# Expert products of a mixture-of-experts layer in plain fp32, with deeper buffers

## The chip, the cores and the metric

The kernel runs on one core of a Trainium2 chip. The metric is the device time of one execution in microseconds (us); the time shown for a kernel is the median of its runs. The engines are TensorE (PE in the profile, PEld for its weight loads), VectorE (DVE), ScalarE (ACT), GpSimd (POOL) and SyncE (SP, which here only issues DMAs). GpSimd also issues DMAs: the indirect ones, whose row numbers lie in SBUF.

## The reference

A transformer block with modulation (adaLN): layer norm, causal attention with 16 heads, a second layer norm, and a mixture of experts. The change touches the routed experts alone. For them the reference computes, per expert e of 64, with `buf[e]` the rows of up to 96 tokens that chose e:

```python
h = jax.nn.silu(jnp.einsum('ech,ehf->ecf', buf, w_gate)) * jnp.einsum('ech,ehf->ecf', buf, w_up)
out = jnp.einsum('ecf,efh->ech', h, w_down)
gathered = out[se, jnp.minimum(pos, CAP - 1)] * valid.astype(x.dtype)[:, None]
w = topk_w.reshape(-1)[order].astype(x.dtype)[:, None]
return jax.ops.segment_sum(gathered * w, tok, num_segments=Tn)
```

The sum goes, times the modulation row gb, on top of x, the attention and the shared expert. Here H = 512, F = 192, a slot table of CAP = 96 rows per expert, and 4 batches of 1024 tokens. All data is fp32.

## The kernel before, in words

The program is written by hand, engine by engine, with semaphores. Four batches run one after the other (attention, router, shared expert; the rows without routed experts go to `out` in DRAM, and the normed rows with the router's dense weights to a table `htab`). After the last batch the token lists of the experts are merged on VectorE, and then comes the stage that the change touches: 64 experts one after the other, from about 1605 us of the profile to the end.

Per expert e, with r its buffer number:

- **GpSimd** gathers the 96 rows by an indirect DMA (`gather`, L767) into one of 8 buffers `gath`, and at the end adds the 96 weighted rows to `out` by an indirect accumulating DMA (`scatter`, L775). Its order is scatter(e), gather(e + 8). scatter(e) waits for ye(e) and for the landing of scatter(e - 1) (semaphore `sc`): two experts may hold the same token, so the additions follow each other.
- **SyncE** loads the weights: `weg` (gate and up, 768 KB, L464) and `wed` (down, 384 KB, L469), 4 buffers each, in the order down(e), gate/up(e + 1). Gate/up weights wait for `wgl`, down weights for `dne`.
- **TensorE** turns the rows (`turn_x`, L1640, into PSUM pB), multiplies gate and up (`gate_up`, through the helper `split_mm`, L1427, into pA), multiplies down (`down`, L1656, into pC, plain fp32 with two products), looks up gb for each slot by a one-hot product (L1661, pD) and turns the hidden rows (`turn_h`, L1668). Its order is gate_up(e), turn_x(e + 1), down(e - 1), turn_h(e).
- **ScalarE** takes the tanh of the gate (L898), copies turned rows (`xcopy`, L872, the high part `gt[0]`), hidden rows (`htcopy`, L885) and gb (`gbcopy`, L879) out of PSUM, and rounds the gate/up weights to their high part (`weights_high`, L892).
- **VectorE** copies the one-hot columns (`ohcopy`, L1347), forms the hidden rows (`gated`, L1353 and L1356), takes the low part of the rows (`rows_low`, L1371) and of the weights (`weights_low`, L1376), and multiplies the down products with the token's weight and gb into one of 2 buffers `ye` (`weighted`, L1364). weighted(e) waits for the landing of scatter(e - 2), which last read the buffer.

High and low part: a value is written as hi + lo, with hi rounded to the format float32r in which TensorE takes one pass over a product, and `split_mm` adds three products for each of the 4 tiles of 128 rows of H: hi*hi, lo*hi and hi*lo, 12 matmuls of 384 columns per expert.

```python
terms = [(k, a, b) for k in range(n) for a, b in ((0, 0), (1, 0), (0, 1))]
```

What sets the order is the program text of each engine and the semaphores; nothing is planned or reordered. Before the first expert VectorE waits for `g12` (one-hot rows and parts of gb, 15 small DMAs, L653 and L655), and all its work on the experts stands behind that wait.

Of the kernel before, what the change touches and what calls it, by code (L numbers as in the profile page):

```python
# [87 lines left out]
def beside(n):  # L88
# [131 lines left out]
    "we3": "",  # L220
    "wd0": "down weights, by buffer",
    "wd1": "",
    "wd2": "",
    "wd3": "",
    "ga0": "an expert's rows gathered, by buffer",
# [10 lines left out]
    "gtl": "their low part",  # L236
    "wgh": "high part of gate/up weights",
    "wgl": "their low part",
# [15 lines left out]
def build(nc, x, wqkvo, bq, bk, bv, bo, gate_w, bias, w_gu, w_dn, ws_gu, ws_dn, c_t, wmod, out):  # L254
# [10 lines left out]
    with ctx:  # L265
# [126 lines left out]
        NW = 4  # L392
        NGA = 8
        weg = [at(f"weg{n}", 6 * KiB * n, [P, KT, 2 * F]) for n in range(NW)]
        wed = [at(f"wed{n}", 24 * KiB + 4 * KiB * n, [FH + 1, 2, D]) for n in range(NW)]
        gath = [at(f"gath{n}", 145 * KiB + 2304 * n, [CAP, HW]) for n in range(NGA)]

        gt = [[at(f"gt{n}_{m}", (58, 118)[n] * KiB + 1536 * m, [P, KT, CAP], F32R) for m in range(2)] for n in range(2)]
        wgs = [[at(f"wgs{n}_{m}", (120 + 12 * n + 6 * m + 1) * KiB, [P, KT, 2 * F], F32R) for m in range(2)] for n in range(2)]
        the = [at(f"the{n}", 62 * KiB + 768 * n, [CAP, F]) for n in range(2)]  # L400
        hae = [at(f"hae{n}", 64 * KiB + 768 * n, [CAP, F]) for n in range(2)]
        hhe = [at(f"hhe{n}", 66 * KiB + 768 * n, [CAP, F]) for n in range(2)]
        hte = [at(f"hte{n}", 68 * KiB + 768 * n, [FH + 1, 2, CAP]) for n in range(2)]
        gbs = [at(f"gbs{n}", 70 * KiB + 2048 * n, [CAP, D]) for n in range(2)]
        ye = [at(f"ye{n}", 74 * KiB + 2048 * n, [CAP, D]) for n in range(2)]
        ohc = [at(f"ohc{n}", 79 * KiB + 256 * n, [3 * B, CAP], BF16) for n in range(2)]
        idu = at("idu", 80 * KiB, [CAP, E], U32)
        oh = at("oh", 81 * KiB, [3 * B, E * CAP], BF16)
        gb12 = at("gb12", 94 * KiB, [3 * B, D], BF16)
        fz = at("fz", 103 * KiB, [E, CAP])  # L410
        idf = at("idf", 104 * KiB, [E, CAP])
        oge = at("oge", 105 * KiB, [E, CAP])
        ohb = [at(f"ohb{n}", 106 * KiB + 256 * n, [E, CAP], BF16) for n in range(B)]
        gbr = at("gbr", 108 * KiB, [B, D])
        gbp = [at(f"gbp{n}", 110 * KiB + 1024 * n, [B, D], BF16) for n in range(3)]
        gbq = [at(f"gbq{n}", 114 * KiB + 2048 * n, [B, D]) for n in range(2)]
# [9 lines left out]
        s_we, s_wd = ([s[f"{x}{n}"] for n in range(NW)] for x in ("we", "wd"))  # L426
        s_ga = [s[f"ga{n}"] for n in range(NGA)]
# [55 lines left out]
        def _(sp):  # L483
# [172 lines left out]
            load_down(sp, NW - 1, NW - 1, False)  # L656
            load_gate_up(sp, NW, 0, True)

            with sp.Fori(0, (E - NW) // NW - 1) as k:
# [10 lines left out]
        def _(pool):  # L670
# [91 lines left out]
            def gather(e):  # L762

                if e >= NGA:
                    pool.wait_ge(s["ye"], e - (NGA - 1))
                pool.sem_inc(s["pas"], 1)
                pool.indirect_dma_start(gath[e % NGA][:, :], None, htab,  # L767
                                        bass.IndirectOffsetOnAxis(ap=idu[:, e:e + 1], axis=0)).then_inc(s_ga[e % NGA], 16)

            def scatter(e):  # L770
                pool.wait_ge(s["ye"], e + 1)
                if e:
                    pool.wait_ge(s["sc"], e * 16)
                pool.sem_inc(s["pas"], 1)
                pool.indirect_dma_start(out, bass.IndirectOffsetOnAxis(ap=idu[:, e:e + 1], axis=0), ye[e % 2][:, :], None,  # L775
                                        compute_op=ALU.add).then_inc(s["sc"], 16)
# [6 lines left out]
            for e in range(NGA):  # L783
                gather(e)
            for e in range(E):
                scatter(e)
                if e + NGA < E:
                    gather(e + NGA)
# [4 lines left out]
        def _(act):  # L793
# [76 lines left out]
            def xcopy(e, r):  # L870
                act.wait_ge(s["xte"], e + 1)
                act.activation(gt[0][r % 2][:, :, :], pB[:, r % 2, 0:KT * CAP].rearrange("p (k q) -> p k q", k=KT),  # L872
# [15 lines left out]
            def weights_high(e, r, uses):  # L888
                act.wait_ge(s_we[r % 4], uses)
                if r >= 2:  # L890
                    act.wait_ge(s["gue"], e - 1)
                act.activation(wgs[0][r % 2][:, :, :], weg[r % 4][:, :, :], ACT.Copy).then_inc(s["wgh"], 1)  # L892

# [8 lines left out]
            weights_high(0, 0, 16)  # L902
            xcopy(0, 0)
            weights_high(1, 1, 16)
            slot(0, 0, True, True)
            weights_high(2, 2, 16)
            htcopy(0, 0, True)
            slot(1, 1, True, True)
            weights_high(3, 3, 16)
            gbcopy(0, 0, True)  # L910
            htcopy(1, 1, True)
            slot(2, 2, True)
            weights_high(4, 4, 32)
            gbcopy(1, 1, True)
            htcopy(2, 2, False)
            with act.Fori(0, (E - NW) // NW - 1) as k:
                for r in range(NW):
                    e = k * NW + (r + 3)
                    slot(e, r + 3, True)
                    weights_high(k * NW + (r + 5), r + 5, k * 16 + 16 * ((r + 5) // 4 + 1))  # L920
                    gbcopy(k * NW + (r + 2), r + 2, False)
                    htcopy(e, r + 3, False)
            for e in range(E - NW - 1, E):
                slot(e, e, e + 1 < E)
                if e + 2 < E:
                    weights_high(e + 2, e + 2, 16 * ((e + 2) // 4 + 1))
# [6 lines left out]
        def _(dve):  # L933
# [445 lines left out]
            weights_low(0, 0)
            rows_low(0, 0)  # L1380
            weights_low(1, 1)
            for e in range(3):
                ohcopy(e, e, e < 2)
                gated(e, e, e < 2)
                rows_low(e + 1, e + 1)
                weights_low(e + 2, e + 2)
                if e:
                    weighted(e - 1, e - 1, True)
# [8 lines left out]
            for e in range(E - NGA + 3, E):  # L1397
                ohcopy(e, e, False)
                gated(e, e, False)
                if e + 1 < E:  # L1400
                    rows_low(e + 1, e + 1)
                weighted(e - 1, e - 1, False)
                if e + 2 < E:
                    weights_low(e + 2, e + 2)
            weighted(E - 1, E - 1, False)
# [3 lines left out]
        def _(pe):  # L1409
# [329 lines left out]
```

## Time and profile before

| | |
|---|---|
| median of 3 runs | 2129.31 us (2125.38 to 2135.08) |
| profiled execution, its own time | 2134.6 us |
| its span in the profile | 2132.8 us |
| busy share of the span | PE 81%, PEld 50%, DVE 63%, ACT 35%, POOL 24% |
| mean granted TensorE clock | 0.9 of full speed |
| moved by DMA | 299.61 MB, mean 140 GB/s |

The profiled execution's own time is 1.8 us above its span; it lies 5.3 us above the median. Busy shares are averages over stages with different limits. A profile row gives start and length in us, engine, line, operation, the tiles written and read, and in brackets how long the engine had been idle before it and what ended that. For a wait on several semaphores the last one by the profile is named. "issue" is time in which the engine waited for nothing that the profile shows.

### The profile page before, as it was taken

How to read it: one execution, taken by the hardware profiler on the slowest of the kernel's cores; microseconds unless marked ns; L12 is line 12 of the kernel's file. 1: busy time of each engine (PE TensorE's matmuls, PEld its weight loads, DVE VectorE, ACT ScalarE, POOL GpSimd, SP SyncE). 2: the span in 40 equal slices, each digit the busy share in tenths (PEclk: the TensorE clock that was granted, in tenths of full speed). 3: DMA queues.
4: the chain of work that ended last, by engine and by line, in shares of the span. 5: the costliest groups of instructions: out<-in, count | busy, mean ns of one | idle time of the engine just before them, and what ended most of it. 6: DMA issues, size and time to landing. Idle time of an engine off the chain costs nothing. (4 is left out here: it accounts for less than half of the span.)

```text
span 2132.8 us, 28196 instructions
## 1 busy us (share of the span) xinstructions
PE 1737.8 (81%) x9301; PEld 1067.4 (50%) x9301; DVE 1352.8 (63%) x3430; ACT 756.8 (35%) x1440; POOL 502.6 (24%) x348
## 2 busy tenths in 40 slices
PE   4399999879999887899998799999815777777774
PEld 0275444657544465754456674445613444444542
DVE  3556877855677785567787556878784444444442
ACT  2313554231455423145532314553103343434331
POOL 2000102410010241000133100013312555455452
PEclk9698999889999999999999899999956888889887
DMA  9784213148422314842221583332135776767763
GB/s 352 264 212 136 61 71 110 65 150 218 120 61 72 116 57 169 211 107 61 106 89 49 184 208 96 73 117 77 46 121 145 202 217 200 220 200 211 209 182 58
DMA packets 105411, 299.61 MB, mean 140 GB/s; under 512 B 23591, under 2 KB 24243, under 8 KB 99223
## 3 DMA queue, kind: packets, MB, share of 16 engines
q1 hardware_dynamic: 94012, 271.17, 41.2%
q0 software_dynamic: 11264, 26.75, 6.1%
q8 instruction: 73, 1.20, 0.3%
q14 instruction: 62, 0.50, 0.1%
HBM read 221.85 MB, written 75.47 MB: 139 GB/s over the span
## 5 line engine op out<-in xcount | busy, mean ns | idle before, releaser
L1135 DVE CUSTOM_DVE_ANT_0 pD<-pD,mask 128x512 f32<-128x512 f32 (+3 forms) x512 | 284.3, 576 | 87.5 <-PE pD L1473 84.5
L841 ACT ACTIVATE p_buf<-pA 128x512 f32<-128x512 f32 (+3 forms) x512 | 242.4, 498 | 226.4 <-PE pA L1493 138.4
L724 POOL TENSOR_TENSOR od<-od,tmp 128x512 f32<-128x512 f32 x32 | 41.0, 1281 | 905.3 <-DVE tmp L1166 905.3
L775 POOL DMA_INDIRECT out<-ye,idu x64 | 182.9, 2858 | 253.9 <-issue 188.2
L1427 PE MATMUL pA<-wgs,gt 128*96 128x384 f32 x768 | 197.2, 421 | 16.4 <-DVE gt L1371 13.4
L1364 DVE SCALAR_TENSOR_TENSOR ye<-pC,gath,gbs 96x512 f32<-96x512 f32 x64 | 47.8, 747 | 255.7 <-DMA out<-ye,idu 242.9
L1489 PE MATMUL pA<-q_stk,k_stk 97*128 97x512 f32 (+3 forms) x512 | 199.5, 414 | 1.6 <-ACT p_buf L841 1.6
L1473 PE MATMUL pD<-k_stk,q_stk 97*128 97x512 f32 (+3 forms) x512 | 189.8, 391 | 2.7 <-DVE mx L1135 2.2
L1135 DVE CUSTOM_DVE_ANT_0 pB<-pB,mask 128x512 f32<-128x512 f32 (+3 forms) x256 | 149.2, 583 | 49.4 <-PE pB L1473 47.6
L1427 PEld LDWEIGHTS pA<-wgs,gt 128*96 128x96 f32 x768 | 155.5, 210 | 45.1 <-DVE gt L1371 28.0
L1507 PE MATMUL pC<-p_buf,v_rows 128*32 128x512 f32 (+3 forms) x1536 | 166.9, 507 | 2.0 <-ACT od L477 2.0
L1507 PE MATMUL pC<-p_buf,ones 128*32 128x512 f32 (+3 forms) x1536 | 165.2, 502 | 0.0
L841 ACT ACTIVATE p_buf<-pB 128x512 f32<-128x512 f32 (+3 forms) x256 | 124.3, 486 | 101.4 <-PE pB L1493 97.5
L1489 PEld LDWEIGHTS pA<-q_stk,k_stk 97*128 97x128 f32 x512 | 100.2, 199 | 114.9 <-ACT p_buf L841 96.0
L1473 PEld LDWEIGHTS pD<-k_stk,q_stk 97*128 97x128 f32 x512 | 97.8, 197 | 69.1 <-DVE mx L1135 47.7
L1656 PE MATMUL pC<-wed,hte 97*96 97x512 f32 x256 | 124.3, 609 | 0.6 <-ACT hte L885 0.6
L1376 DVE TENSOR_TENSOR wgs<-weg,wgs 128x1536 fp32r<-128x1536 f32 x64 | 111.7, 1745 | 16.6 <-DMA oh<-ohb 14.5
L1473 PE MATMUL pB<-k_stk,q_stk 97*128 97x512 f32 (+3 forms) x256 | 100.0, 390 | 20.6 <-DMA k_stk<-scr_row 16.4
L1668 PE MATMUL pD<-ident,hhe 96*96 96x96 f32 x128 | 27.1, 300 | 106.3 <-DVE hhe L1356 106.2
L1135 DVE DVE_READ_ACCUMULATOR2_ANT mx<- 128x1 f32 x768 | 108.1, 141 | 0.0
L892 ACT ACTIVATE wgs<-weg 128x1536 fp32r<-128x1536 f32 x64 | 94.4, 1475 | 37.2 <-DMA weg<-in_w_gu 37.2
L1489 PE MATMUL pB<-q_stk,k_stk 97*128 97x512 f32 (+3 forms) x256 | 103.1, 403 | 0.0
(227 smaller groups left out, 3288.6 us busy)
## 6 DMA issues: line engine op xcount, KB each, us to landing
weg<-in_w_gu SPq DMA_DIRECT2D x64, 768.0 KB, 5.4
q_stk<-scr_qk SPq DMA_DIRECT2D x48, 512.0 KB
k_stk<-scr_qk SPq DMA_DIRECT2D x48, 512.0 KB
wed<-in_w_dn SPq DMA_DIRECT2D x64, 384.0 KB, 3.7
scr_qk<-hi_s SPq DMA_DIRECT2D x64, 256.0 KB, 2.1
scr_qk<-lo_s SPq DMA_DIRECT2D x64, 256.0 KB, 2.3
x_rows<-in_x SPq DMA_DIRECT2D x10, 1024.0 KB, 8.3
wq<-scr_w SPq DMA_DIRECT2D x10, 1024.0 KB, 6.2
```

The costliest lines, as they stand in the source:

```text
L724: pool.tensor_tensor(od[:, 0, :], od[:, 0, :], tmp[:, 1, :], ALU.mult).then_inc(s["an"], 1)
L775: pool.indirect_dma_start(out, bass.IndirectOffsetOnAxis(ap=idu[:, e:e + 1], axis=0), ye[e % 2][:, :], None, compute_op=ALU.add).then_inc( ...
L841: act.activation(p_buf[:, st % 2, j, q0:CH], score_bank[v % 3][:, q0:CH], ACT.Exp).then_inc(s["ex"], 1)
L892: act.activation(wgs[0][r % 2][:, :, :], weg[r % 4][:, :, :], ACT.Copy).then_inc(s["wgh"], 1)
L1135: dve.tensor_tensor_reduce(unit_bank[n % 3][:, 0:w], unit_bank[n % 3][:, 0:w], mask[:, x0:x0 + w], 1.0, -3e38, ALU.add, ALU.max, mx[:, j, ...
L1364: dve.scalar_tensor_tensor(out=ye[r % 2][:, :], in0=pC[0:CAP, r % 2, :], scalar=gath[r % NGA][:, bass.ds(e + D, 1)], in1=gbs[r % 2][:, :], ...
L1376: dve.tensor_tensor(wgs[1][r % 2][:, :, :], weg[r % 4][:, :, :], wgs[0][r % 2][:, :, :].bitcast(F32), ALU.subtract).then_inc(s["wgl"], 1)
L1427: last = pe.matmul(dst, lhs(a, k), rhs(b, k), start=t == 0, stop=t == len(terms) - 1)
L1473: pe.matmul(unit_bank[n % 3][:, 0:w], q_stk[g % 3][0:STK, j, i * P:i * P + P], k_stk[g % 3][0:STK, j, kc * CH:kc * CH + w], start=True, st ...
L1489: last = pe.matmul(score_bank[v % 3][:, q0:CH], k_stk[g % 3][0:STK, j, kt * P:kt * P + P], q_stk[g % 3][0:STK, j, c * CH + q0:(c + 1) * CH ...
L1507: last = pe.matmul(pC[j * DH:(j + 1) * DH, bank, q0:CH], lhs, p_buf[:, st % 2, j, q0:CH], start=first, stop=final, skip_group_check=True)
L1656: last = pe.matmul(pC[0:CAP, r % 2, :], hte[r % 2][:, k, :], wed[r % 4][:, k, :], start=k == 0, stop=k == 1)
```

## The change

Gate and up are multiplied in plain fp32, straight from the loaded weights and one copy of the turned rows: `weights_high`, `weights_low`, `rows_low`, the tiles `wgs`, the second `gt` and the semaphores `gtl`, `wgh`, `wgl` go. `gate_up` waits for the copied rows and for the weights' DMA itself, and issues 4 matmuls. SBUF that comes free holds 8 buffers each of `weg` and `wed` in place of 4, and 4 of `ye` in place of 2. The loads wait for `gue` (gate and up products of the expert seven before) in place of `wgl`; before the first expert the first 4 experts' weights are loaded as before, with the fourth down load now among them, and those of experts 4 to 7 behind the DMAs of `g12`. The order on each engine is otherwise kept; GpSimd sets the last row of 10 tiles (8 `wed`, 2 `hte`) to zero in place of 6.

```diff
         def load_gate_up(sp, e, r, reused):
             if reused:
-                sp.wait_ge(s["wgl"], e - (NW - 1))
+                sp.wait_ge(s["gue"], e - (NW - 1))
...
-            for e in range(NW):
+            for e in range(4):
                 load_gate_up(sp, e, e, False)
-                if e < NW - 1:
-                    load_down(sp, e, e, False)
+                load_down(sp, e, e, False)
...
-            load_down(sp, NW - 1, NW - 1, False)
+            for e in range(4, NW):
+                load_gate_up(sp, e, e, False)
+                load_down(sp, e, e, False)
...
-            def weighted(e, r, early):
+            def weighted(e, r):
                 dve.wait_ge(s["dne"], e + 1)
                 dve.wait_ge(s["gbs"], e + 1)
-                if not early:
-                    dve.wait_ge(s["sc"], (e - 1) * 16)
-                dve.scalar_tensor_tensor(out=ye[r % 2][:, :], in0=pC[0:CAP, r % 2, :], scalar=gath[r % NGA][:, bass.ds(e + D, 1)],
+                if r >= NY:
+                    dve.wait_ge(s["sc"], (e - (NY - 1)) * 16)
+                dve.scalar_tensor_tensor(out=ye[r % NY][:, :], in0=pC[0:CAP, r % 2, :], scalar=gath[r % NW][:, bass.ds(e + D, 1)],
                                          in1=gbs[r % 2][:, :], op0=ALU.mult, op1=ALU.mult).then_inc(s["ye"], 1)
...
-            with dve.Fori(0, (E - NGA) // NGA) as k:
-                for r in range(NGA):
-                    e = k * NGA + (r + 3)
-                    ohcopy(e, r + 3, False)
-                    gated(e, r + 3, False)
-                    rows_low(k * NGA + (r + 4), r + 4)
-                    weighted(k * NGA + (r + 2), r + 2, False)
-                    weights_low(k * NGA + (r + 5), r + 5)
...
+            with dve.Fori(0, E // NW - 1) as k:
+                for r in range(NW):
+                    e = k * NW + (r + NW)
+                    ohcopy(e, r, False)
+                    gated(e, r, False)
+                    weighted(k * NW + (r + NW - 1), r + NW - 1)
...
-            def gate_up(e, r):
-                pe.wait_ge(s["gtl"], e + 1)
-                pe.wait_ge(s["wgl"], e + 1)
-                split_mm(pA[0:CAP, r % 2, 0:2 * F], lambda a, k: gt[a][r % 2][:, k, :], lambda b, k: wgs[b][r % 2][:, k, :],
-                         KT).then_inc(s["gue"], 1)
+            def gate_up(e, r, uses):
+                pe.wait_ge(s["gte"], e + 1)
+                pe.wait_ge(s_we[r % NW], uses)
+                for k in range(KT):
+                    last = pe.matmul(pA[0:CAP, r % 2, 0:2 * F], gt[r % 2][:, k, :], weg[r % NW][:, k, :], start=k == 0,
+                                     stop=k == KT - 1)
+                last.then_inc(s["gue"], 1)
```

In the order of VectorE's instructions, one expert of the stage before reads (`ye` is the weighted rows, `wgs` and `gt` the low parts; the number behind a name is its tile's):

```order
L1347 COPY ohc_198<-oh 12x96
L1353 SCALAR_TENSOR_TENSOR hae_188<-the_186,pA 96x192
L1356 SCALAR_TENSOR_TENSOR hhe_190<-hae_188,pA 96x192
L1371 TENSOR_TENSOR gt_0_179<-pB,gt_0_177 128x384
L1364 SCALAR_TENSOR_TENSOR ye_195<-pC,gath_171,gbs_193 96x512
L1376 TENSOR_TENSOR wgs_1_184<-weg_162,wgs_1_182 128x1536
```

and in the changed kernel, from one weighted product to the next (`ye_197` to `ye_200` are its four buffers):

```order
L1351 SCALAR_TENSOR_TENSOR ye_199<-pC,gath_179,gbs_195 96x512
L1334 COPY ohc_201<-oh 12x96
L1340 SCALAR_TENSOR_TENSOR hae_189<-the_187,pA 96x192
L1343 SCALAR_TENSOR_TENSOR hhe_191<-hae_189,pA 96x192
L1351 SCALAR_TENSOR_TENSOR ye_200<-pC,gath_180,gbs_196 96x512
```

Both TENSOR_TENSOR rows are gone, so nothing stands between a weighted product and the next expert's one-hot copy and hidden rows.

On TensorE the end of one gate/up product (its last 3 of 12 matmuls) and what follows it read before:

```order
L1427 MATMUL pA<-wgs_0_181,gt_0_177 96x384
L1427 MATMUL pA<-wgs_0_181,gt_0_179 96x384
L1427 MATMUL pA<-wgs_0_183,gt_0_177 96x384
L1640 MATMUL pB<-ident,gath_176 128x96 x4
L1656 MATMUL pC<-wed_166,hte_192 96x512 x2
L1661 MATMUL pD<-gb_201,ohc_198 96x512
L1668 MATMUL pD<-ident,hhe_189 96x96 x2
```

and in the changed kernel the whole expert is

```order
L1608 MATMUL pA<-weg_165,gt_185 96x384 x4
L1600 MATMUL pB<-ident,gath_182 128x96 x4
L1618 MATMUL pC<-wed_172,hte_194 96x512 x2
L1623 MATMUL pD<-gb_205,ohc_202 96x512
L1630 MATMUL pD<-ident,hhe_191 96x96 x2
```

The order of the five steps is the same; 12 matmuls became 4, which read the loaded weights `weg` themselves.

## Rows read from the trace of the kernel before

**Rows 1.** Page, chain that ended last, its lines with their shares of the span.

```profile
DMA out<-ye,idu 13%; PE pC L1507 4%; PE pC L1427 2%; PE pA L1489 1%; PE pD L1473 1%; PE pA L1427 1%; PE pB L1489 1%; DMA k_stk<-scr_row 1%; PE pB L1473 1%; DMA scr_qk<-lo_s 1%; DVE lb L990 0%; DVE keys L992 0%; PE pD L1427 0%; DVE h2b L1270 0%; DVE x_rows L1252 0%
```

**Rows 2.** Windows: us, busy and count by engine, TensorE clock, DMA share, GB/s.

```profile
1900.00:2000.00 100.00, 77.17 (x308) 49.32 (x308) 46.53 (x78) 39.73 (x65) 51.85 (x27) 0.87 0.69 198
```

**Rows 3.** Chain in order of time, 1800 to 1840: start, us, what.

```profile
1810.14 4.27 DMA out<-ye,idu
...
1814.42 3.19 issue
```

**Rows 4.** Lines, 1600 to 2133: busy us, mean ns, idle before and its releasers.

```profile
L1427 PE MATMUL pA<-wgs,gt 128*96 128x384 f32 x768 | 197.2, 421 | 16.4 <-DVE gt L1371 13.4
...
L775 POOL DMA_INDIRECT out<-ye,idu x64 | 182.9, 2858 | 253.9 <-issue 188.2 <-DMA out<-ye,idu 37.3 <-DVE ye L1364 28.5
...
L1376 DVE TENSOR_TENSOR wgs<-weg,wgs 128x1536 fp32r<-128x1536 f32 x64 | 111.7, 1745 | 16.6 <-DMA oh<-ohb 14.5 <-ACT wgs L892 2.1
...
L1364 DVE SCALAR_TENSOR_TENSOR ye<-pC,gath,gbs 96x512 f32<-96x512 f32 x64 | 47.8, 747 | 255.7 <-DMA out<-ye,idu 242.9 <-ACT gbs L879 12.8
```

**Rows 5.** Timeline, VectorE and GpSimd, at four places: start, us, what, idle before.

```profile
1640.36 1.76 DVE L1376 TENSOR_TENSOR wgs<-weg,wgs 128x1536 fp32r<-128x1536 f32 x1 [0.66 <-ACT wgs L892]
...
1640.65 2.28 POOL L767 DMA_INDIRECT gath<-htab,idu  x1 [0.30 <-issue]
...
1663.94 1.75 DVE L1376 TENSOR_TENSOR wgs<-weg,wgs 128x1536 fp32r<-128x1536 f32 x1
...
1663.96 3.04 POOL L775 DMA_INDIRECT out<-ye,idu  x1 [6.00 <-issue]
...
2010.30 1.75 DVE L1376 TENSOR_TENSOR wgs<-weg,wgs 128x1536 fp32r<-128x1536 f32 x1
...
2011.42 1.95 POOL L775 DMA_INDIRECT out<-ye,idu  x1 [3.95 <-issue]
...
2116.52 1.40 POOL L775 DMA_INDIRECT out<-ye,idu  x1 [3.54 <-DMA out<-ye,idu]
...
2121.44 1.40 POOL L775 DMA_INDIRECT out<-ye,idu  x1 [3.52 <-DMA out<-ye,idu]
```

**Rows 6.** Timeline, TensorE, two experts following each other at 1640.

```profile
1640.57 2.31 PE L1427 MATMUL pA<-wgs,gt 128*96 128x384 f32 x12
...
1643.05 1.88 PE L1656 MATMUL pC<-wed,hte 97*96 97x512 f32 x4
...
1645.36 2.33 PE L1427 MATMUL pA<-wgs,gt 128*96 128x384 f32 x12
```

**Rows 7.** DMA queues, 1650 to 2100: packets, MB, share of 16 engines.

```profile
q1 hardware_dynamic: 14528, 66.85, 45.7%
q0 software_dynamic: 9947, 23.43, 24.3%
```

**Rows 8.** Timeline, weight loads (SPq) and scatters, 1825 to 1856.

```profile
1825.15 3.03 POOL L775 DMA_INDIRECT out<-ye,idu  x1 [3.06 <-issue]
...
1827.38 0.33 SPq L464 DMA_DIRECT2D weg<-in_w_gu  x1
...
1834.41 3.03 POOL L775 DMA_INDIRECT out<-ye,idu  x1 [5.00 <-issue]
...
1848.87 3.04 POOL L775 DMA_INDIRECT out<-ye,idu  x1 [3.53 <-issue]
...
1849.20 0.33 SPq L464 DMA_DIRECT2D weg<-in_w_gu  x1
...
1855.90 3.04 POOL L775 DMA_INDIRECT out<-ye,idu  x1 [2.76 <-issue]
```

**Rows 9.** Timeline, start of the experts.

```profile
1621.14 1.76 DVE L1376 TENSOR_TENSOR wgs<-weg,wgs 128x1536 fp32r<-128x1536 f32 x1 [14.49 <-DMA oh<-ohb]
...
1628.76 0.56 PE L1668 MATMUL pD<-ident,hhe 96*96 96x96 f32 x2 [0.54 <-DVE hhe L1356]
...
1638.85 1.49 POOL L775 DMA_INDIRECT out<-ye,idu  x1 [23.38 <-DVE ye L1364]
```

More of the change, by code:

```diff
@@ L220 @@
     "we3": "",
+    "we4": "",
+    "we5": "",
+    "we6": "",
+    "we7": "",
     "wd0": "down weights, by buffer",
@@ L224 @@
     "wd3": "",
+    "wd4": "",
+    "wd5": "",
+    "wd6": "",
+    "wd7": "",
     "ga0": "an expert's rows gathered, by buffer",
@@ L235 @@
     "gte": "their high part",
-    "gtl": "their low part",
-    "wgh": "high part of gate/up weights",
-    "wgl": "their low part",
     "gue": "gate and up products",
@@ L399, in build @@
[L399 to L413, printed above, removed]
@@ L414, in build @@
-        gbr = at("gbr", 108 * KiB, [B, D])
-        gbp = [at(f"gbp{n}", 110 * KiB + 1024 * n, [B, D], BF16) for n in range(3)]
-        gbq = [at(f"gbq{n}", 114 * KiB + 2048 * n, [B, D]) for n in range(2)]
+        wed = [at(f"wed{n}", (72 + 4 * n) * KiB, [FH + 1, 2, D]) for n in range(NW)]
+        gath = [at(f"gath{n}", 145 * KiB + 2304 * n, [CAP, HW]) for n in range(NW)]
+        gt = [at(f"gt{n}", 104 * KiB + 1536 * n, [P, KT, CAP]) for n in range(2)]
+        the = [at(f"the{n}", 107 * KiB + 768 * n, [CAP, F]) for n in range(2)]
@@ new lines, in build @@
+        hae = [at(f"hae{n}", 107 * KiB + 1536 + 768 * n, [CAP, F]) for n in range(2)]
+        hhe = [at(f"hhe{n}", 110 * KiB + 768 * n, [CAP, F]) for n in range(2)]
+        hte = [at(f"hte{n}", 110 * KiB + 1536 + 768 * n, [FH + 1, 2, CAP]) for n in range(2)]
+        gbs = [at(f"gbs{n}", (113 + 2 * n) * KiB, [CAP, D]) for n in range(2)]
+        ye = [at(f"ye{n}", (117 + 2 * n) * KiB, [CAP, D]) for n in range(NY)]
+        ohc = [at(f"ohc{n}", 125 * KiB + 256 * n, [3 * B, CAP], BF16) for n in range(2)]
@@ new lines, in build @@
+        idu = at("idu", 125 * KiB + 512, [CAP, E], U32)
+        oh = at("oh", 126 * KiB, [3 * B, E * CAP], BF16)
+        gb12 = at("gb12", 138 * KiB, [3 * B, D], BF16)
+        fz = at("fz", 139 * KiB, [E, CAP])
+        idf = at("idf", 139 * KiB + 512, [E, CAP])
+        oge = at("oge", 140 * KiB, [E, CAP])
+        ohb = [at(f"ohb{n}", 140 * KiB + 512 + 256 * n, [E, CAP], BF16) for n in range(B)]
+        gbr = at("gbr", 142 * KiB, [B, D])
+        gbp = [at(f"gbp{n}", (65 + n) * KiB, [B, D], BF16) for n in range(3)]
@@ L418, in build @@
+        gbq = [at(f"gbq{n}", (68 + 2 * n) * KiB, [B, D]) for n in range(2)]
         for n in BATCH_SIGNALS:
@@ L425, in build @@
         s_xi, s_hw, s_pw = [s["xi0"], s["xi1"]], [s["hw0"], s["hw1"]], [s[f"pw{n}"] for n in range(4)]
-        s_we, s_wd = ([s[f"{x}{n}"] for n in range(NW)] for x in ("we", "wd"))
-        s_ga = [s[f"ga{n}"] for n in range(NGA)]
+        s_we, s_wd, s_ga = ([s[f"{x}{n}"] for n in range(NW)] for x in ("we", "wd", "ga"))
         s_wst, s_wwr = [s["wst0"], s["wst1"]], [s["wwr0"], s["wwr1"]]
@@ L782, in _ @@
             pool.wait_ge(s["idt"], 2)
-            for e in range(NGA):
+            for e in range(NW):
                 gather(e)
@@ L786, in _ @@
                 scatter(e)
-                if e + NGA < E:
-                    gather(e + NGA)
+                if e + NW < E:
+                    gather(e + NW)
             pool.wait_ge(s["sc"], 16 * E)
@@ L900, in slot @@
                     xcopy(e + 1, r + 1)
-            weights_high(0, 0, 16)
             xcopy(0, 0)
[L904 to L923, printed above, removed]
+            for e in range(4):
+                slot(e, e, True, e < 2)
+                if e:
+                    gbcopy(e - 1, e - 1, e < 3)
+                htcopy(e, e, e < 2)
+            with act.Fori(0, (E - 4) // 4 - 1) as k:
+                for r in range(4):
+                    e = k * 4 + (r + 4)
+                    slot(e, r, True)
+                    gbcopy(k * 4 + (r + 3), r + 3, False)
+                    htcopy(e, r, False)
+            for e in range(E - 4, E):
                 slot(e, e, e + 1 < E)
-                if e + 2 < E:
-                    weights_high(e + 2, e + 2, 16 * ((e + 2) // 4 + 1))
                 gbcopy(e - 1, e - 1, False)
@@ L1397, in _ @@
[L1397 to L1405, printed above, removed]
+                    weighted(e - 1, e - 1)
+            with dve.Fori(0, E // NW - 1) as k:
[4 more added lines that the diff above has]
+                    weighted(k * NW + (r + NW - 1), r + NW - 1)
@@ L1408, in _ @@
+            weighted(E - 1, E - 1)
         @block.tensor
@@ L1655, in down @@
                 for k in range(2):
-                    last = pe.matmul(pC[0:CAP, r % 2, :], hte[r % 2][:, k, :], wed[r % 4][:, k, :], start=k == 0, stop=k == 1)
+                    last = pe.matmul(pC[0:CAP, r % 2, :], hte[r % 2][:, k, :], wed[r % NW][:, k, :], start=k == 0, stop=k == 1)
                 last.then_inc(s["dne"], 1)
@@ L1670, in turn_h, with expert @@
                 last.then_inc(s["hte"], 1)
+            def expert(e, r, k, first=False, last=False):
+                gate_up(e, r, k * 16 + 16 * (r // NW + 1))
+                if not last:
+                    turn_x(e + 1, r + 1, k * 16 + 16 * ((r + 1) // NW + 1))
+                if not first:
+                    down(e - 1, r - 1, r < 3, k * 16 + 16 * ((r - 1) // NW + 1))
+                turn_h(e, r, first)
             pe.wait_ge(s["ez"], NW + 2)
@@ L1674, in _ @@
             for e in range(3):
-                gate_up(e, e)
-                turn_x(e + 1, e + 1, 16)
-                if e:
-                    down(e - 1, e - 1, True, 16)
-                turn_h(e, e, e == 0)
-            def both(e, r, k):
-                gate_up(e, r)
-                turn_x(e + 1, r + 1, k * 16 + 16 * ((r + 1) // NGA + 1))
-                down(e - 1, r - 1, False, k * 32 + 16 * ((r - 1) // NW + 1))
-                turn_h(e, r, False)
-            with pe.Fori(0, (E - NGA) // NGA) as k:
-                for r in range(3, NGA + 3):
-                    both(k * NGA + r, r, k)
-            for e in range(E - NGA + 3, E - 1):
-                both(e, e, 0)
-            gate_up(E - 1, E - 1)
-            down(E - 2, E - 2, False, 16 * (E // 4))
-            turn_h(E - 1, E - 1, False)
-            down(E - 1, E - 1, False, 16 * (E // 4))
+                expert(e, e, 0, first=e == 0)
+            with pe.Fori(0, (E - NW) // NW) as k:
+                for r in range(3, NW + 3):
+                    expert(k * NW + r, r, k)
+            for e in range(E - NW + 3, E):
+                expert(e, e, 0, last=e == E - 1)
+            down(E - 1, E - 1, False, 16 * (E // NW))
 def _tiles(a):
```

50 lines of the change are left out of this document (13 added, 37 removed).

## The prediction

> **What bounds the kernel now.** I read the page's chain first. Among its lines the scatter into `out` is by far the largest, with 13% of the span [rows 1], and it belongs to the expert stage alone. The chain in order of time shows there nothing but the scatter's DMA, 4.27 us, and then a stretch called issue [rows 3]; that stretch is the same transfer, still on its way, for GpSimd's next scatter must wait until the one before has landed. The groups by line agree: GpSimd's idle time before its 64 scatters is 253.9 us, and VectorE idles 242.9 us in front of the weighted rows for landings of scatters [rows 4]. So 64 scatters stand in a row, the first issued at 1638.85 [rows 9], the last at 2121.44 [rows 5]: 482.6 us over 63 intervals, **7.66 us each**. The other engines have slack: in a stretch of 100 us in the middle TensorE is busy 77.17, VectorE 46.53, and the DMA engines 0.69 of the time [rows 2].
>
> An interval has two parts: GpSimd's own span of the scatter, on average 2.86 us [rows 4], and the rest until the next may start, 7.66 - 2.86 = 4.80 us. Now look at the spans one by one. Most of them read 3.04 and begin together with the low part of the weights on VectorE, 1.75 us, whose two inputs lie in SBUF [rows 5]. Where that work began 1.12 us earlier, the scatter took 1.95, and where there is none, at the end, 1.40 [rows 5]. A gather that came 0.29 us into it took 2.28 [rows 5]. Each time GpSimd ends about 1.40 (gather: 0.93, the difference) after VectorE has let go: 1663.94 + 1.75 + 1.40 = 1667.09 against 1667.00 as read. **VectorE's split holds the scatter up for 1.64 us**, on the chain.
>
> **The change, part by part.**
>
> *Low part of the weights.* It goes, 64 times 1.745 us of VectorE [rows 4]. VectorE is off the chain; what counts is that the scatter's span falls from 2.86 to 1.40 on average: 63 x 1.46 = 92 us off, if the rest of an interval stays as it is. The Trainium skill, page "SBUF — State Buffer", section "Who interferes with whom", speaks against this: there a `tensor_tensor` did not stall a DMA issued by GpSimd, because it takes only the read side of the port the two engines share, and writing descriptors needs the other (the page calls this inferred). By that rule these 92 us would stay. The 3.04 against 1.40 disagrees; the same section does let an instruction with two SBUF inputs block GpSimd's reads, and this DMA reads its row numbers from SBUF.
>
> *The rest of an interval.* With nothing else moving it is 3.52 (the last two scatters: 1.40 after 3.52 idle) [rows 5]. With weight loads beside it, it depends on when they are issued: one issued 2.2 us into the scatter's interval gives 1834.41 - 1825.15 - 3.03 = 6.23, one issued at its beginning 1855.90 - 1848.87 - 3.04 = 3.99 [rows 8]. Those are the two ends, 3.52 and 6.23, against the mean 4.80. The same bytes must now pass in less time: queues q1 and q0 take 45.7 + 24.3 = 70% of the DMA engines [rows 7], that is 5.36 us for each expert's 7.66, so at 6.5 us the share is 0.82. I take 5.15, somewhat above the mean: the loads are still issued in pairs once per expert after the down product, and then a scatter will rarely find the engines idle. So **1.40 + 5.15 = 6.55 us** under load.
>
> *The last dozen.* TensorE may now be four weighted experts ahead instead of two, and the weights are loaded eight ahead, so some 12 scatters at the end meet no load any more. For them I take 5.4, just above what TensorE needs (next part). Sum of intervals: 51 x 6.55 + 12 x 5.4 = 399 in place of 483: **-84 us**.
>
> *Plain fp32 on TensorE.* Two experts following each other without a wait stand 1645.36 - 1640.57 = 4.79 apart, of it 2.31 for the 12 gate/up matmuls; the down product, already plain fp32, takes 1.88 for 2 x 512 columns, 1.84 ns per column [rows 6]. 4 x 384 columns are then 2.82. TensorE's round grows to 4.79 - 2.31 + 2.82 = **5.30 us**, 33 us more in all. It is covered by the scatter's 6.55 and costs nothing as long as the granted clock is over 5.30 / 6.55 = 0.81. In the stretch read it was 0.87, with idle gaps in front of `turn_h` [rows 2] that now get shorter.
>
> *High part and low part of rows, ScalarE's copy.* Off the chain on both engines; VectorE's 46.53 in 100 us falls by about 30. Nothing.
>
> *Eight weight buffers.* `gate_up` now waits for the DMA of its weights, behind it everything on TensorE. The load goes out seven experts ahead, some 45 us, against a transfer that fits in one interval. Nothing. *Four `ye` buffers*: the scatter never waits for a weighted row any more; it did so 28.5 us in all, 23.4 of them for the very first [rows 4, 9]. I count the remaining 5 us into the rounding.
>
> *The start.* VectorE's first work stood behind `g12` and began at 1621.14, and the scatter of expert 0 went out at 1638.85 [rows 9]. Before, two weight splits and a row split came first, TensorE had to wait for them, and `turn_h` of expert 0 ran at 1628.76, 10.1 us ahead of the scatter [rows 9]. Now the first gate/up product needs nothing from VectorE; after `g12` only the one-hot copy and the two hidden-row steps stand before `turn_h`, which comes near 1622.4. Of the 10.1 us, one split on VectorE goes (1.75) and the longer product comes (0.5 at full clock, 2 at half): scatter 0 at about 1632, **-7 us**. The loads of experts 4 to 7, which now follow `g12`, can delay its last transfers: -2 at worst. GpSimd's four more memsets fall into its idle time before the first gather.
>
> **Sum.** -84 - 7 = -91. Against the profiled execution's own 2134.6 this gives 2044; that execution is 5.3 above the median of the runs, which would give 2038. I forecast **2041 us**.
>
> **The rivals.**
>
> 1. *The loads collide less, and TensorE or the DMA engines become the bound.* With rest 4.0 the chain would need 5.40, as much as TensorE's 5.30 and the DMA's 5.36. Intervals of 5.5 all through: 63 x 5.5 = 347, -136 - 7: 1992. For it: intervals with a rest of 3.99 exist [rows 8]. Against: three limits within 0.1 us of each other do not all keep full pace. Chance 0.15.
>
> 2. *Denser loads give the gain back.* The loads follow the down product, that follows the release of a `ye` buffer, and so they are locked to the scatter; if they lock into the bad place, the rest is near 6.0 each time: 51 x 7.4 + 12 x 5.4 = 442, -41 - 7: 2087. Up to 6.23 it is 2099. For it: 6.23 already turns up regularly. Chance 0.18.
>
> 3. *The change does not take what it should from the chain*: the scatter's span stays at 3.04 for another reason than VectorE. Then only the start is won: 2128, no change that counts. Against it the four spans [rows 5]. Chance 0.03.
>
> 4. *TensorE's clock falls.* TensorE, with its plain fp32 round of 5.30, stalls once per expert at `turn_h`. If the granted clock fell there to the lower of its two levels (1.2 of 2.4 GHz) and stayed, the round would be 10.6: 63 x 10.6 = 668 in place of 483, 2313, slower than before. It decides from a mean clock under 5.30 / 7.66 = 0.69, where TensorE alone would take today's interval. Against it 0.87, at more idle time than the new round leaves [rows 2]. Chance 0.03.
>
> **How the numbers follow.** The forecast's case (intervals under load of 6.0 to 7.1) has chance 0.61 and by itself reaches from 2013 to 2069. The range takes in most of rivals 1 and 2: **1996 to 2094**. About half a per cent, 11 us, is what can be told from no change. Faster by more: 0.61 + 0.15 + 0.18 = 0.94. Within: 0.03. Slower: 0.03.
>
> **What would show it.** Right: no TENSOR_TENSOR of `wgs` or `gt` on VectorE; scatter spans of 1.40 throughout; scatter 0 near 1632 and the last about 399 later; the chain still the scatter's DMA, with idle time of GpSimd ended by it; gate/up matmuls of 2.8 us together at full clock; DMA share above 0.8 in the middle; the last dozen intervals shorter than the others. Wrong: scatter spans still near 3 us (rival 3); GpSimd waiting for `ye` and the chain on TensorE (rivals 1 and 4, told apart by clock and interval); intervals over 7.1 with spans of 1.40 (rival 2); TensorE waiting for `weg`.

## The result and the profile after

The changed kernel takes **2055.7 us** (median of 4 runs, 2052.7 to 2060.1) against 2130.1 of the kernel before beside it (4 runs, 2125.4 to 2135.1): a ratio of **0.9651, interval 0.963 to 0.9673**, 3.5% faster. The profiled execution took 2056.61 (span 2054.9, mean granted clock 0.921) against 2134.6, so 78.0 us less.

The groups by line of the expert stage (1600 to 2055, columns as in [rows 4]) of the changed kernel:

```profile
L1608 PE MATMUL pA<-weg,gt 128*96 128x384 f32 x512 | 193.7, 525 | 1.3 <-issue 0.7 <-ACT gt L876 0.6
...
L779 POOL DMA_INDIRECT out<-ye,idu x64 | 91.8, 1435 | 269.9 <-issue 215.9 <-DMA out<-ye,idu 30.0 <-DVE ye L1351 24.0
...
L1351 DVE SCALAR_TENSOR_TENSOR ye<-pC,gath,gbs 96x512 f32<-96x512 f32 x64 | 47.8, 747 | 284.5 <-DMA out<-ye,idu 239.1 <-ACT gbs L883 45.5
```

The scatter's span went from a mean of 2.86 to 1.435 us. The 64 scatters still make the chain: GpSimd idles 269.9 us ahead of them, most of it put down to issue or to the scatter before, and VectorE idles 239.1 us for their landings. GpSimd's idle time is even a little longer than the 253.9 of [rows 4]. No row of the stage has TensorE waiting for `weg`.

GpSimd's timeline (start, us, what, idle before) at three places of the stage:

```profile
1628.95 1.49 POOL L779 DMA_INDIRECT out<-ye,idu  x1 [15.05 <-DVE ye L1351]
...
1638.05 1.45 POOL L779 DMA_INDIRECT out<-ye,idu  x1 [6.38 <-DMA out<-ye,idu]
...
1647.22 1.43 POOL L779 DMA_INDIRECT out<-ye,idu  x1 [6.48 <-issue]
...
1785.58 1.44 POOL L779 DMA_INDIRECT out<-ye,idu  x1 [6.07 <-issue]
1790.63 1.44 POOL L779 DMA_INDIRECT out<-ye,idu  x1 [2.37 <-issue]
...
2038.67 1.41 POOL L779 DMA_INDIRECT out<-ye,idu  x1 [3.42 <-DMA out<-ye,idu]
...
2043.48 1.40 POOL L779 DMA_INDIRECT out<-ye,idu  x1 [3.40 <-issue]
```

Where the time went: the first scatter starts at 1628.95 instead of 1638.85 (-9.9; 1.6 of it arose ahead of the stage, as the first gather begins at 1604.11 after 1605.69 before). From the first to the last it is 414.5 us instead of 482.6 (-68.1): 63 intervals of 6.58 instead of 7.66. Together -78.0. The intervals are not alike: the first 6 take 8.75, the next 46 take 6.67, the last 11 take 5.04.

The windows of the changed kernel (columns as in [rows 2]) for these three stretches:

```profile
1640.00:1690.00 50.00, 46.66 (x168) 21.32 (x167) 12.91 (x34) 14.72 (x36) 14.86 (x13) 1.00 0.98 291
1700.00:1900.00 200.00, 170.92 (x573) 77.44 (x571) 46.92 (x122) 49.89 (x120) 71.14 (x61) 0.95 0.85 238
1990.00:2040.00 50.00, 33.01 (x114) 14.46 (x112) 10.48 (x26) 9.88 (x24) 17.66 (x14) 0.85 0.39 57
```

The DMA share falls from 0.98 over 0.85 to 0.39, and the interval falls with it. In the middle VectorE is at 23% (46.92 of 200), and the granted clock is 0.95; in the same stretch of the kernel before it was 0.87.

TensorE's timeline of two experts that follow each other without a wait:

```profile
1626.70 2.75 PE L1608 MATMUL pA<-weg,gt 128*96 128x384 f32 x8
...
1629.62 1.88 PE L1618 MATMUL pC<-wed,hte 97*96 97x512 f32 x4
...
1631.98 2.75 PE L1608 MATMUL pA<-weg,gt 128*96 128x384 f32 x8
```

Its round is 1631.98 - 1626.70 = 5.28 us (4.79 in [rows 6]); each fp32 matmul has two records. It is shorter than the mean interval wherever loads run.

### The profile page after: what moved, and what is told of

Read it like the earlier page. It is cut to its first block and busy times, and to the rows that moved or that the text cites. A ratio compares the mean times of both kernels' runs of the same rounds, so it can differ in the third digit from the quotient of the medians.

```text
span 2054.9 us, 27260 instructions
## 1 busy us (share of the span) xinstructions
PE 1719.1 (84%) x9045; PEld 990.8 (48%) x9045; DVE 1221.5 (59%) x3302; ACT 667.7 (32%) x1376; POOL 414.5 (20%) x352
## 5 line engine op out<-in xcount | busy, mean ns | idle before, releaser
L1351 DVE SCALAR_TENSOR_TENSOR ye<-pC,gath,gbs 96x512 f32<-96x512 f32 x64 | 47.8, 747 | 284.5 <-DMA out<-ye,idu 239.1
L1608 PE MATMUL pA<-weg,gt 128*96 128x384 f32 x512 | 193.7, 525 | 1.3 <-issue 0.7
L779 POOL DMA_INDIRECT out<-ye,idu x64 | 91.8, 1435 | 269.9 <-issue 215.9
L1608 PEld LDWEIGHTS pA<-weg,gt 128*96 128x96 f32 x512 | 84.4, 175 | 73.2 <-issue 72.2
L1387 PE MATMUL pC<-h_hi,wq 128*128 128x512 f32 x256 | 88.0, 406 | 6.3 <-ACT hi_s L837 6.0
L1387 PE MATMUL pC<-wv,h_hi 128*128 128x512 f32 x256 | 85.2, 402 | 0.0
L1387 PE MATMUL pC<-h_hi,wk 128*128 128x512 f32 x256 | 84.8, 397 | 0.0
```

Source lines behind the costliest of these rows:

```text
L1351: dve.scalar_tensor_tensor(out=ye[r % NY][:, :], in0=pC[0:CAP, r % 2, :], scalar=gath[r % NW][:, bass.ds(e + D, 1)], in1=gbs[r % 2][:, :], ...
L1387: last = pe.matmul(dst, lhs(a, k), rhs(b, k), start=t == 0, stop=t == len(terms) - 1)
L1608: last = pe.matmul(pA[0:CAP, r % 2, 0:2 * F], gt[r % 2][:, k, :], weg[r % NW][:, k, :], start=k == 0, stop=k == KT - 1)
```

## The experiments

The kernels ran in three groups, each with its own runs of the kernel before, to which its ratios refer: 2128.34 beside e1 to e4, 2131.74 beside e5 to e8, 2129.14 beside e9 to e12. The changed kernel ran apart from them, and once more as e10. The theory: the gain is the scatter's span, freed from VectorE's two-input subtraction, and what remains is the scatter's collision with the loads. "First" is the start of the first scatter, the three numbers after it are the mean intervals of the first 6, the next 46 and the last 11 in the profiled execution. The changed kernel and e10, the same program, differ there by 2.3 us in the start and by 0.12 in the middle; smaller differences between two rows tell nothing. The code below shows the lines that carry each change, with `...` between places that lie apart; comments behind `#` name the run that a line belongs to.

| kernel | median us | ratio, interval | first | 6 / 46 / 11 |
|---|---|---|---|---|
| before | 2130.1 | 1 | 1638.85 | 7.97 / 7.69 / 7.37 |
| changed | 2055.7 | 0.9651, 0.963-0.9673 | 1628.95 | 8.75 / 6.67 / 5.04 |
| e1 before, one input | 2071.1 | 0.9732, 0.9684-0.9779 | 1636.73 | 7.18 / 6.87 / 5.57 |
| e2 changed + two inputs | 2121.9 | 0.9968, 0.9947-0.9989 | 1629.11 | 9.28 / 7.73 / 6.18 |
| e3 changed + one input | 2041.8 | 0.9585, 0.9548-0.9621 | 1624.15 | 9.26 / 6.81 / 4.91 |
| e4 no later loads | 1968.5 | 0.9254, 0.9221-0.9288 | 1619.16 | 5.44 / 5.26 / 5.21 |
| e5 loads in pieces | 2043.5 | 0.9571, 0.9512-0.963 | 1626.68 | 9.13 / 6.42 / 4.94 |
| e6 loads swapped | 2050.4 | 0.962, 0.9576-0.9664 | 1623.58 | 9.33 / 6.56 / 4.81 |
| e7 two `ye` | 2050.8 | 0.9616, 0.9571-0.9661 | 1628.04 | 8.78 / 6.50 / 5.31 |
| e8 four weight buffers | 2049.7 | 0.9598, 0.9548-0.9649 | 1626.78 | 7.03 / 6.74 / 5.28 |
| e9 four, in pieces | 2040.8 | 0.9594, 0.9573-0.9614 | 1626.96 | 6.88 / 6.44 / 5.36 |
| e10 changed again | 2054.5 | 0.9663, 0.9637-0.9688 | 1631.26 | 8.66 / 6.55 / 4.96 |
| e11 half of the products | 2063.2 | 0.9696, 0.9681-0.971 | 1624.34 | 9.50 / 6.68 / 4.99 |
| e12 no later gathers | 2028.1 | 0.9505, 0.9468-0.9542 | 1628.85 | 8.09 / 6.19 / 5.05 |

### The cause of the long span: e1, e2, e3

e1, the kernel before, from the third expert on:

```diff
-                dve.tensor_tensor(wgs[1][r % 2][:, :, :], weg[r % 4][:, :, :], wgs[0][r % 2][:, :, :].bitcast(F32),
-                                  ALU.subtract).then_inc(s["wgl"], 1)
+                dve.tensor_reduce(wred[:, r % 4, :], weg[r % 4][:, :, :], AX_X, ALU.add).then_inc(s["wgl"], 1)
```

> The kernel before, with its buffers and its 12 matmuls, but from expert 2 on VectorE's low part of the gate/up weights (two inputs in SBUF, 1.75 us) is replaced by a sum over the same 128 x 1536 elements (one input in SBUF, about the same length); the low part of the weights stays that of the first two experts, so this much of the computation is left out. Theory (the split held GpSimd's scatter up): the scatter spans fall from 3.04 to about 1.44 and the time from 2130 to 2045 to 2085, without one deeper buffer. Rival (the gain came from the deeper buffers, or from engines that have less to do): 2120 to 2140, spans whatever.

e2 and e3, the changed kernel with one line behind the weighted product, on two constant tiles:

```diff
                                          in1=gbs[r % 2][:, :], op0=ALU.mult, op1=ALU.mult).then_inc(s["ye"], 1)
+                dve.tensor_tensor(dso[r % 2][:, :], dsa[:, :], dsb[:, :], ALU.subtract)      # e2
+                dve.tensor_reduce(dso[r % 2][:, 0:1], dsa[:, :], AX_X, ALU.add)              # e3
```

> The changed kernel with an idle VectorE subtraction of two SBUF tiles of 128 x 1536 elements (1.75 us) behind each weighted product, where the low part stood. Theory: scatter spans back to about 3.0, 63 x 1.6 us on the chain: 2115 to 2160. Rival (VectorE has slack and the spans are no cause): 2045 to 2070.

> The same place and nearly the same length, but a sum over one SBUF tile of 128 x 1536 elements. Theory (it is the second input in SBUF): spans stay at 1.44, 2045 to 2070. Rival (it is VectorE's time that counts, not its inputs): as long as with two inputs, 2115 to 2160.

The groups by line, 1650 to 1950, of e1:

```profile
L1381 DVE TENSOR_REDUCE wred<-weg 128x4 f32<-128x1536 f32 x44 | 76.5, 1738 | 0.0
...
L776 POOL DMA_INDIRECT out<-ye,idu x44 | 63.2, 1436 | 184.0 <-issue 171.0 <-DMA out<-ye,idu 7.4 <-DVE ye L1365 5.6
```

of e2:

```profile
L1359 DVE TENSOR_TENSOR dso<-dsa,dsb 128x1536 f32<-128x1536 f32 x40 | 69.8, 1744 | 0.0
...
L782 POOL DMA_INDIRECT out<-ye,idu x39 | 118.0, 3025 | 142.5 <-issue 132.3 <-DVE ye L1357 10.2
```

and of e3:

```profile
L1359 DVE TENSOR_REDUCE dso<-dsa 128x1 f32<-128x1536 f32 x44 | 76.5, 1738 | 0.0
...
L782 POOL DMA_INDIRECT out<-ye,idu x43 | 61.8, 1436 | 189.5 <-issue 183.4 <-DVE ye L1357 6.1
```

VectorE is busy 1.74 us per expert at about the same place in all three. With two SBUF inputs the scatter's span is 3.025, with one it is 1.436. The times of e1 and e2 lie in the ranges of the theory, that of e3 3 us below it. A timeline of e2 shows one such pair:

```profile
1791.63 1.75 DVE L1359 TENSOR_TENSOR dso<-dsa,dsb 128x1536 f32<-128x1536 f32 x1
...
1791.65 3.04 POOL L782 DMA_INDIRECT out<-ye,idu  x1 [3.00 <-issue]
```

61 of e2's 64 scatters meet the subtraction. All of them end 1.27 to 1.36 us after it does, whether they began with it (spans 3.03 to 3.06) or while it ran (1.95 to 2.96); the three that do not meet it take 1.40.

So it is neither the kind of matmul nor VectorE's time. The two instructions differ in what they write as well (1536 elements a partition, 1 or 4), but writing doesn't do it. Ahead of the experts, e2 fills its constant tile with a memset, which writes 1536 elements a partition and reads no array:

```profile
1605.00 1.34 DVE L1332 MEMSET dsa<- 128x1536 f32 x1 [0.50 <-DVE ohb L1329]
1605.05 0.93 POOL L774 DMA_INDIRECT gath<-htab,idu  x1 [0.30 <-issue]
```

The gather begins 0.05 us into the memset, lies wholly within it and takes its usual 0.93, where a gather that began 0.29 us into the subtraction took 2.28 [rows 5]. e3 shows the same pair (1600.67 and 1600.72). Two rows of the changed kernel's timeline show an instruction that reads and writes:

```profile
1658.85 0.93 POOL L771 DMA_INDIRECT gath<-htab,idu  x1 [0.30 <-issue]
...
1658.95 0.75 DVE L1351 SCALAR_TENSOR_TENSOR ye<-pC,gath,gbs 96x512 f32<-96x512 f32 x1 [1.99 <-ACT gbs L883]
```

The weighted product lies wholly within the gather, reads one array from PSUM (`pC`) and one from SBUF (`gbs`), writes 512 elements a partition, and the gather again takes 0.93. What is left is the second array read from SBUF. Which of GpSimd's accesses is held up by it, no run here separates. One such instruction per expert gives back all of the changed kernel's gain except about that of the start: e2 stands 6.5 us under the kernel before. In the other direction, e1 takes 57 of the 74 us with the old buffers and all 12 matmuls. That e3 comes out even a little faster than the changed kernel itself is not explained; its profiled execution, with a middle of 6.81, was the slowest of its five runs (2059.93; the others 2036.4 to 2044.5), so its rows cannot tell.

### What the rest of an interval is: e4, e12, e5, e6

e4 takes out the loop of loads, so that every expert after the eighth uses weights already there:

```diff
-            with sp.Fori(0, E // NW - 2) as k:
-                for r in range(NW):
-                    load_down(sp, k * NW + (NW + r), r, True)
-                    load_gate_up(sp, k * NW + (NW + r + 1), (r + 1) % NW, True)
...
-                pe.wait_ge(s_we[r % NW], uses)
+                pe.wait_ge(s_we[r % NW], 16)
```

> The changed kernel without the weight loads of experts 8 to 63, which use the weights of the first eight (this much is left out). Theory (what is left of an interval over the bare scatter is collision with the loads): the intervals fall from 6.58 to TensorE's round of 5.27, 1970 to 1990, and the chain goes over to TensorE. Rival (the scatter waits for its own writes and the gathers): intervals 6.2 to 6.6, 2030 to 2056.

Its windows, 1700 to 1800, and its waits, 1640 to 1940 (who, for whom: us, times, longest):

```profile
1700.00:1800.00 100.00, 100.00 (x361) 46.10 (x360) 28.87 (x76) 30.57 (x76) 44.82 (x39) 1.00 0.44 79
```

```profile
POOL out L769 <- DVE ye L1341: 126.2, 47, 3.9
```

Without loads the interval is 5.27 on average, only the first takes 7.63. TensorE is busy all the time, and GpSimd now waits for weighted rows: the chain has gone over to TensorE's round. The loads therefore cost the changed kernel (6.58 - 5.27) x 63 = 82 us, and perhaps more under a shorter round of TensorE, as the last intervals of the changed kernel go down to 4.81. The time, 1968.5, is 1.5 us under the expected range.

e12 leaves the loads and takes away the gathers after the first eight:

```diff
-                if e + NW < E:
-                    gather(e + NW)
...
-                pe.wait_ge(s_ga[r % NW], uses)
+                pe.wait_ge(s_ga[r % NW], 16)
```

> The changed kernel without the gathers of experts 8 to 63, which use the rows of the first eight (this much is left out). Theory (the collision is with whatever fills the DMA engines): the gathers are a seventh of an expert's bytes, 6.7 under load falls to about 6.2, 2020 to 2035. Rival (it is only the weight loads): 2045 to 2057.

The middle goes from 6.55 (e10, the same group) to 6.19, the time from 2054.5 to 2028.1, as expected. In the changed kernel GpSimd still idles at least 2.17 us behind each gather before the next scatter, so the gathers' own 0.93 us lie within the wait for the landing; what e12 wins is in the main what their transfers cost the scatters.

e5 cuts each load: gate and up in 4 pieces of 1.5 KB runs in place of 6 KB, down in 2. e6 exchanges the two loads of a step.

```diff
-            sp.dma_start(weg[r][:, :, :], w_gu[bass.ds(e, 1)].rearrange("o p k f -> (o p) k f")).then_inc(s_we[r], 16)
+            src = w_gu[bass.ds(e, 1)].rearrange("o p k f -> (o p) k f")
+            for q in range(KT):
+                sp.dma_start(weg[r][:, q:q + 1, :], src[:, q:q + 1, :]).then_inc(s_we[r], 16)
...
```

> The changed kernel with each gate/up load cut into four DMAs (one per 128 rows of H, 1.5 KB runs in place of 6 KB) and each down load into two (2 KB runs). Theory (loads delay the scatter because their long runs stand in turn with the scatter's 2 KB rows on each DMA engine): intervals under load fall from 6.7 to 6.0 or less, 2010 to 2030. Rival (the bytes are what counts): 2050 to 2062; if short runs cost DMA time, up to 2090.

```diff
-                    load_down(sp, k * NW + (NW + r), r, True)
                     load_gate_up(sp, k * NW + (NW + r + 1), (r + 1) % NW, True)
+                    load_down(sp, k * NW + (NW + r), r, True)
```

> The changed kernel with SyncE's loop the other way round, gate/up(e + 1) ahead of down(e), so that the two loads go out some 2 us apart (at the end of gate_up and of down) and not together. Theory (it matters when in the scatter's interval the loads come): a shift of more than 10 us, and I expect faster, 2030 to 2045. Rival (only their sum counts): 2050 to 2060.

Both expectations missed: 2043.5 lies between the two ranges given for e5, 2050.4 in that of e6's rival. With pieces the middle is 6.42, not 6.0 or less; with the order exchanged it is 6.56, not told apart from 6.55 of e10. In e6 the two loads do go out apart, 2.07 and 3.31 us at 1700 in place of 0.60, and it changes nothing that these runs can tell. Whether the pieces of e5 change something is not shown: its middle lies 0.13 under e10's, no more than the changed kernel and e10 differ, and its interval touches the changed kernel's.

### The buffers: e7, e8, e9, e10

```diff
-        NY = 4
+        NY = 2          # e7
+        NB = 4          # e8, e9: four buffers of weights; the loads wait for e - 3
```

> The changed kernel with 2 buffers of weighted rows in place of 4. Theory (the chain is the scatter alone, which hardly waited for weighted rows): 2045 to 2070. Rival (the deeper buffer carries part of the gain): 2075 to 2100.

> The changed kernel with 4 weight buffers in place of 8 (4 buffers of weighted rows kept). Theory (loads land well within an interval or two, four buffers are enough): 2045 to 2070, with less crowding of the DMA engines at the start. Rival (TensorE waits for weights): 2075 to 2110, with TensorE's waits for weg in the profile.

Neither loses anything against the changed kernel: both buffers of the change are worth nothing that these runs can tell. The eight weight buffers even cost the start: the first six intervals take 8.66 to 9.50 in every kernel with eight and all its loads and gathers, against 7.03 in e8 with four. Over all 63 intervals that comes back: 410.4 us in e8, 414.5 and 407.6 in the changed kernel and e10. The rows show where the start is lost. The DMA issues of the changed kernel between 1625 and 1680 (KB each, median us to landing):

```profile
weg<-in_w_gu SPq DMA_DIRECT2D x10, 768.0 KB, 10.2
wed<-in_w_dn SPq DMA_DIRECT2D x11, 384.0 KB, 7.9
out<-ye,idu POOLq DMA_INDIRECT x6, 7.8
```

and of e8:

```profile
weg<-in_w_gu SPq DMA_DIRECT2D x11, 768.0 KB, 7.5
wed<-in_w_dn SPq DMA_DIRECT2D x10, 384.0 KB, 6.1
out<-ye,idu POOLq DMA_INDIRECT x8, 6.3
```

As many loads are issued in these 55 us, but with eight buffers nine more have been issued just before, between 1614.60 and 1619.79. The last four of them land only between 1629.7 and 1635.8, behind the start of the first scatter, and the loads that follow take long as well: the gate/up loads issued at 1627.04 and 1632.26 land after 13.7 and 12.1 us, those of e8 at 1624.88 and 1630.09 after 5.3 and 7.2. A scatter then lands after 7.8 us in place of 6.3. The early loads alone do not do it: e4 has eight of the nine and no later ones, and there only the first interval is long, 7.63, and the next five take 4.8 to 5.2.

e9 joins e8 and e5; e10 is the changed kernel again, in the same group.

> The changed kernel with four weight buffers (loads cannot run far ahead at the start) and the loads cut into four and two DMAs. Theory (the two work on different stretches: crowding at the start, long runs in the middle): their gains over the changed kernel, some 6 and 12 us, add up: 2030 to 2040. Rival (each was the spread between runs, or only the bytes count): 2043 to 2057.

> The changed kernel once more, beside the three kernels of this call: the spread of its time. 2045 to 2060.

GpSimd's timeline of e9, at the first scatters:

```profile
1626.96 1.49 POOL L781 DMA_INDIRECT out<-ye,idu  x1 [16.91 <-DVE ye L1353]
...
1632.64 1.45 POOL L781 DMA_INDIRECT out<-ye,idu  x1 [2.95 <-DMA out<-ye,idu]
...
1639.10 1.43 POOL L781 DMA_INDIRECT out<-ye,idu  x1 [3.77 <-DMA out<-ye,idu]
```

The second scatter follows after 5.68 us, where in the changed kernel it took 9.10. **e9, 2040.8 us, beats both kernels**: 0.9573 to 0.9614 against 0.9637 to 0.9688 of e10, about 0.7% less than the changed kernel. It lies 0.8 us above its expected range. That the two gains add up is not shown: e8 alone has 0.9598 and e5 alone 0.9571, and their intervals overlap e9's.

### TensorE's longer round: e11

```diff
-                for k in range(KT):
+                for k in range(KT // 2):
```

> The changed kernel with the gate/up products over the first half of H alone (2 matmuls in place of 4, half of the sum is left out): TensorE's round falls from 5.27 to about 3.9. Theory (TensorE is covered by the scatter's chain): 2043 to 2060. Rival (TensorE is a second bound in the shorter intervals, and plain fp32 costs time): 2010 to 2040.

Its windows, 1700 to 1900:

```profile
1700.00:1900.00 200.00, 145.31 (x447) 63.47 (x447) 44.17 (x118) 50.19 (x119) 70.55 (x60) 0.86 0.83 238
```

With half of the gate and up matmuls the time is 2063.2, not less than the 2054.5 of e10 but some 9 us more, also above both expected ranges, and the middle 6.68. So a shorter round on TensorE wins nothing, and plain fp32 costs the changed kernel nothing that these runs show. In the same stretch the granted clock is 0.86 where the changed kernel had 0.95 and e10 0.92: TensorE, with more idle time, ran part of the stretch at the lower of its two levels, 1.2 and 2.4 GHz. Whether that is what made e11 slower stays open.

## Why the prediction held, and where it missed

The forecast was 2041 us, 1996 to 2094, faster; 2055.7 was measured. Its case holds: intervals under load between 6.0 and 7.1 (6.91 on average over the first 52), spans of 1.4, chain on the scatter. The steps:

- *Low part of the weights.* Right, as cause and as size: spans of 1.435 where 1.40 was forecast, and e2 against e3 shows that it is the two inputs. The prediction's "about 1.40 (gather: 0.93)" behind VectorE's end is a little too long: its own lines give 1.31, 1.32 and 0.81. In the section "Who interferes with whom" of the Trainium skill's page "SBUF — State Buffer" a `tensor_tensor` did not stall a DMA issued by GpSimd; by that rule e2 would have stayed at the changed kernel's time, and e2's 3.025 disagrees. The rule of the same section of the Trainium skill, that a VectorE instruction with at most one SBUF input, outside the two-port modes, does not contend with GpSimd, agrees with 1.436 in e1 and e3.
- *The rest of an interval.* In the middle 6.67 - 1.44 = 5.23, forecast 5.15: right in direction and size, and e4 shows that the loads are the cause. How close it came is partly luck: 5.15 was chosen between 4.80 and 6.23, not worked out, and that the moment of a load's issue decides, from which the two ends were read, found no support in e6. The rest grew as the intervals shrank, so that of 63 x 1.42 = 90 us saved in spans 68 were left.
- *The step that missed: the first intervals.* The term "51 x 6.55" priced all intervals under load alike. The first six took 8.75: 6 x 2.20 = 13 us. Intervals over 7.1 were rival 2's sign, but its mechanism, loads locked to the scatter's landing, is not what happened here. The cause is the part that the prediction priced at nothing, "eight weight buffers": the second four experts' loads, and the loads that follow behind them, lie on the first scatters (7.03 and 6.88 without them, e8 and e9). The prediction had seen these loads, but priced them only against TensorE's wait and the end of `g12`'s transfers.
- *The rest of the sum.* The 46 intervals in the middle add 46 x 0.12 = 5.5. The last ones, 11 x 5.04, against 12 x 5.4, give back 4 us on the eleven and lose 1 on the one less. In all 414.5 against 399. So two of the misses, the first intervals and the last ones, partly cancel.
- *The start.* -9.9 against -7. `turn_h` of the first expert ran at 1619.82 (forecast near 1622.4), 9.1 us ahead of the first scatter (forecast 9.6). Of the difference 2.2 us come from VectorE's first instruction, which began at 1618.94 in place of 1621.14; 1.6 of these lay ahead of the stage. Where the stage begins differs from execution to execution with the same work ahead of it (the first gather at 1604.11 here, 1605.76 in e10, 1598.15 in e6). Counted from that gather, the first scatter comes after 24.84 us, in e10 after 25.50, in place of 33.16: 8.3 and 7.7 less, near the forecast.
- *Plain fp32.* Gate and up 2.75 (forecast 2.82), round 5.28 (5.30), hidden: right, and e11 shows it from the other side.
- *Rivals.* Rival 3 is out: the spans fell. Rival 4 is out: the clock rose to 0.95 in the middle. Rival 1's end, where TensorE is the bound, shows itself in e4 alone, with no loads.

What stays open: why e3 lies under the changed kernel, whether e5's shorter runs do anything, and which of e9's two parts its gain comes from; no run here takes that apart.

## What to carry to other kernels

When GpSimd issues indirect DMAs on the path that sets the end, look at what VectorE does in the same microseconds: here an instruction with two SBUF inputs held the DMA's issue until it was done (3.025 us), and one of the same length with one input did not (1.436), though VectorE had slack either way. This serial chain of transfers paid back part of what it gained in issue, 22 of 90 us, in collisions with the loads beside it. So price the rest of each interval at the new density, stretch by stretch. Deeper prefetch was not free at the start: loads sent early, with the steady loads behind them, lay on the first transfers of the chain. Over the whole stage it neither cost nor gained anything that these runs can tell, so the number of buffers is worth an experiment by itself.

## What the runs showed of the hardware that was not expected

- The difference is sharp: VectorE's 1.744 us with two SBUF inputs give spans of 3.025, its 1.738 us with one give 1.436. A memset that writes as many elements leaves a gather at 0.93.
- A scatter of 96 rows needs, from its start, 1.40 + 3.4 = 4.8 us until the next can start when little else moves, and up to 11.0 beside loads (the interval before 1963.54 in the changed kernel, 8.28 of it idle).
- Less work on TensorE did not raise the speed, and the granted clock was lower: 0.86 with 145.31 us busy of 200 in e11, against 0.95 with 170.92 and 0.92 with 175.24 in the two executions of the changed kernel.
